# A new order of 48 unit steps and 76 row steps in a pairwise-interaction tower, with two split table look-ups, weight loads tied to the gathers, and all couple copies on ScalarE

### What is the reference?

```python
e = jnp.stack([tbl_n[ids[:, n]] for n in range(32)], axis=1)   # (512, 32, 64), shortened: one line per table
row_idx, col_idx = np.triu_indices(32, k=1)                    # 496 pairs
p, q = e[:, row_idx, :], e[:, col_idx, :]
z = jnp.einsum('bpe,fpe,bpf->bp', p, kernel, q)                # kernel (64, 496, 64)
h = jnp.concatenate([z, dense_ctx], axis=1)                    # (512, 512)
h = jnp.maximum(h @ W_top1 + b_top1, 0.0)                      # 512 -> 512
h = jnp.maximum(h @ W_top2 + b_top2, 0.0)                      # 512 -> 256
y = h @ W_top3                                                 # 256 -> 1
```

### Which lines change?

In `WORK` there are 76 row steps and 48 unit steps instead of 72 and 52: the unit of couple 7 with the first four gathered couples becomes four row steps. ScalarE sums 26 units instead of 31, GpSimd 15 instead of 16, VectorE 7 instead of 5. Before couple 8 arrives there are 28 steps, all row steps, instead of 24 row steps and 3 unit steps.

Couples 7 to 15 are copied from PSUM to `x_t` by ScalarE instead of VectorE. The table pair of couple 1 is split into three bfloat16 parts, as that of couple 3 was already. Each 512 KB chunk `q` of the pair weights is loaded only when the `q`-th gathered couple has landed; the dense layers' weights come after all of them.

```diff
-SPLIT_FROM = 2
+SPLIT_FROM = 1
@@
-UNITS = [(7, 0), (8, 0), (9, 0), (10, 0), (11, 0), (11, 4), (12, 0), (12, 4), (13, 0), (13, 4), (14, 0),
-         (14, 4), (15, 4)]
+UNITS = [(8, 0), (9, 0), (10, 0), (11, 0), (11, 4), (12, 0), (12, 4), (13, 0), (13, 4), (14, 0), (14, 4),
+         (15, 4)]
@@
-WORK = ("01r23rrr4rrr+++rr5rrrrr++++6rrrrrr+7rsrsd+rr+8srsr+rdss++9rrss+rrsrr+rArsrr+rsdrB+++srrsr+Crsrs+rs"
-        "sgr+Drrsrr+rrgEsrr+rrs+rggrs+Frsggr+rsgr+sggrs+rsrg+srrrg+gsrg+rsgs+rrst+gdgd")
+WORK = ("01r23rrrr+4rrrr5+rrr+++rr6rrrr++++rr7rrrrr++rrr8rssd++rrdr++9rsrsr+rrrAsd++rss+rrdrBsr++rrsrCrrsd+"
+        "++rsrrrDsrs+rrsr+rgrEgsgg+rrsrs+rgrFrssg+rgsgr+rrsg+gsrrg+srsr++grsgstrgg++rrdd")
@@
-SPLIT_AT = (0, 4)
-SPREAD_AT = (None, HOT_CHUNKS // 2, None)
+SPLIT_AT = {6: (1, 0), 8: (1, 1), 16: (2, 0), 20: (2, 1)}
+SPREAD_AT = (None, HOT_CHUNKS // 4, None)
+COLLECTED_BEHIND = (3, 6, 10, CHUNKS - 1)
@@
-DVE_COPIES = 7
+DVE_COPIES = 16
@@ bank_of
-            return z_ps[:, :] if c == HOT[1] else t_ps[:, :]
+            return z_ps[:, :] if c in HOT[1:] else t_ps[:, :]
@@ block.sync
-            for q in range(1, HOT_AT):
-                load_k(q)
-
-            sp.wait_ge(hot_used, HOT_CHUNKS * len(HOT))
-            for q in range(HOT_AT, CHUNKS):
-                load_k(q)
...
+            for q in range(1, CHUNKS):
+                sp.wait_ge(gathered[min(q, len(GATHERED)) - 1], 16 * 2 * BTILES)
+                if q == HOT_AT:
+
+                    sp.wait_ge(hot_used, HOT_CHUNKS * len(HOT))
+                load_k(q)
+                if q in COLLECTED_BEHIND[:-1]:
+                    collect(COLLECTED_BEHIND.index(q))
@@ match
+                    if made in SPLIT_AT:
+                        split(*SPLIT_AT[made])
@@ look_up
-                if c >= 2:
-                    wait_x(c - 1)
+                if n >= 2:
+
+                    wait_x(HOT[n - 1])
@@ sum_round
+                if q == 0:
+
+                    wait_x(HOT[-1])
```

More of the change, by code:

```diff
@@ L349, in _, with collect @@
             load_table(sp, 5)
-            for q in range(1, HOT_AT):
-                load_k(q)
-            sp.wait_ge(hot_used, HOT_CHUNKS * len(HOT))
-            for q in range(HOT_AT, CHUNKS):
-                load_k(q)
[L356 to L364, removed]
+            def collect(i):
+                c = list(INSIDE)[i]
                 newest = max(INSIDE[c])
@@ L371, in _ @@
                     sp.wait_ge(x_ready_late, newest - DVE_COPIES + 1)
-                if i > 0:
+                if i == 0:
+                    sp.wait_ge(hot_used, HOT_CHUNKS * len(HOT))
+                else:
                     last_inside = NUMBER[STEPS.index((list(INSIDE)[i - 1], None))]
@@ L381, in _ @@
                                      ).then_inc(mixed_in, 16)
+            for q in range(1, CHUNKS):
+                sp.wait_ge(gathered[min(q, len(GATHERED)) - 1], 16 * 2 * BTILES)
+                if q == HOT_AT:
+                    sp.wait_ge(hot_used, HOT_CHUNKS * len(HOT))
+                load_k(q)
+                if q in COLLECTED_BEHIND[:-1]:
+                    collect(COLLECTED_BEHIND.index(q))
+            sp.dma_start(dense_sb, dense_rows).then_inc(dense_in, 16)
+            for g in range(BLOCKS):
+                sp.dma_start(w1_sb[:, g, :], w1[:, g, :]).then_inc(weights_in, 16)
+                sp.dma_start(w2_sb[:, g, :], w2[:, g, :]).then_inc(weights_in, 16)
+            for dst, src in ((b1_sb[:, :], b1), (b2_sb[:, :], b2), (w3_sb[:, :, :], w3)):
+                sp.dma_start(dst, src).then_inc(weights_in, 16)
+            collect(len(INSIDE) - 1)
             sp.wait_ge(y_ready, 1)
@@ L468, in match @@
                     made = n * HOT_CHUNKS + c
-                    if made >= HOT_SLOTS:
-                        dve.wait_ge(hot_used, made - HOT_SLOTS + 1)
                     if made == 0:
@@ L480, in match @@
                         continue
+                    if made in SPLIT_AT:
+                        split(*SPLIT_AT[made])
                     if c == 0:
                         dve.wait_ge(hot_ids_copied, n + 2)
-                    if n >= SPLIT_FROM and c in SPLIT_AT:
-                        split(n, SPLIT_AT.index(c))
+                    if made >= HOT_SLOTS:
+                        dve.wait_ge(hot_used, made - HOT_SLOTS + 1)
                     columns, spread = (one_hot, hot_ids) if n < SPLIT_FROM else (one_hot_bf16, hot_ids_f16)
```

### Where does the old version spend its time?

How to read it: one execution, slowest core, us unless ns; L and a number is a source line. 1 busy time by engine, 2 the same in 40 slices (tenths; PEclk the granted TensorE clock), 3 DMA queues, 4 the chain that set the end, 5 groups by cost and what they waited for, 6 DMA issues and landing times.

```text
span 214.8 us, 3839 instructions
## 1 busy us (share of the span) xinstructions
PE 206.8 (96%) x1068; PEld 77.9 (36%) x1068; DVE 173.3 (81%) x176; ACT 134.3 (63%) x1013; POOL 153.1 (71%) x206
## 2 busy tenths in 40 slices
PE   7899699997999999999999999999999999999994
PEld 6233353333233333233333323333333332344441
DVE  2995819691999999999999999999999999971000
ACT  3214211101029899999999999669899987940313
POOL 4777877777777777777777777988888888880000
PEclk9999999999999999999999999999999999999999
DMA  5999129999111321111321111004000000000000
GB/s 159 262 353 376 31 72 311 376 374 220 39 24 33 74 74 26 34 24 26 79 77 26 27 30 26 15 0 99 0 3 2 0 2 5 0 0 0 0 0 0
DMA packets 9737, 17.61 MB, mean 82 GB/s; under 512 B 2947, under 2 KB 3591, under 8 KB 9717
## 3 DMA queue, kind: packets, MB, share of 16 engines
q1 hardware_dynamic: 6388, 13.96, 20.4%
q0 software_dynamic: 3328, 3.41, 7.5%
HBM read 15.27 MB, written 0.00 MB: 71 GB/s over the span
## 4 chain that ended last, share of the span: by engine, by line
PE 71%; POOL 15%; issue 6%; DMA 4%; DVE 2%; ACT 0%; DVEq 0%
PE bil L663 22%; PE bil L684 21%; POOL x_rows L310 15%; PE z_ps L699 13%; PE bil L745 5%; PE bil L775 3%; DMA x_rows<-tbl_dram,ids_sb 3%; PE t_ps L624 2%; PE bil L675 2%; PE bil L767 2%; DVE prod L512 1%; DMA ids_sb<-ids_dram 1%; PE z_ps L759 1%; ACT prod L446 0%; DVE x_t L529 0%
## 5 line engine op out<-in xcount | busy, mean ns | idle before, releaser
L427 ACT ACTIVATE turned<-turned 128x64 f32<-128x64 f32 x496 | 118.5, 241 | 18.2 <-DVE turned L501 18.1
L310 POOL DMA_INDIRECT x_rows<-tbl_dram,ids_sb x104 | 101.0, 971 | 32.3 <-issue 31.4
L427 ACT ACTIVATION_READ_ACCUMULATOR turned<-turned 128x1 f32 x496 | 92.8, 187 | 0.0
L512 DVE TENSOR_TENSOR prod<-bil,x_t 128x1024 f32<-128x1024 f32 x68 | 80.1, 1215 | 12.1 <-PE bil L684 11.8
L684 PE MATMUL bil<-x_t,k_sb 64*128 64x512 f32 x272 | 69.0, 613 | 0.9 <-ACT x_t L416 0.9
L501 DVE TENSOR_TENSOR turned<-bil,x_rows 128x1024 f32<-128x1024 f32 x52 | 61.7, 1215 | 0.2
L325 POOL TENSOR_TENSOR turned<-turned 128x512 f32<-128x512 f32 (+4 forms) x80 | 48.7, 609 | 5.4 <-DVE turned L501 0.4
L663 PE MATMUL bil<-k_sb,x_t 64*128 64x512 f32 x208 | 51.7, 604 | 0.2 <-DVE x_t L529 0.2
L684 PEld LDWEIGHTS bil<-x_t,k_sb 64*128 64x128 f32 x272 | 23.5, 185 | 38.4 <-issue 22.3
L699 PE MATMUL z_ps<-prod,pick 128*32 128x512 f32 x288 | 36.5, 601 | 0.0
L663 PEld LDWEIGHTS bil<-k_sb,x_t 64*128 64x128 f32 x208 | 18.8, 186 | 28.2 <-issue 13.6
(11 more groups left out here) (53 smaller groups left out, 78.9 us busy)
## 6 DMA issues: line engine op xcount, KB each, us to landing
k_sb<-kpairs_dram SPq DMA_DIRECT2D x16, 512.0 KB, 8.5
late<-x_t SPq DMA_DIRECT2D x16, 128.0 KB
x_rows<-tbl_dram,ids_sb POOLq DMA_INDIRECT x104, 2.5
late<-tbl_dram SPq DMA_DIRECT2D x6, 224.0 KB
late<-w_dram SPq DMA_DIRECT2D x4, 256.0 KB
w_sb<-w_dram SPq DMA_DIRECT2D x4, 128.0 KB
late<-dense_rows_dram SPq DMA_DIRECT2D x1, 256.0 KB, 3.7
late<-tbl_dram SPq DMA_DIRECT2D x6, 26.0 KB
```

The costliest lines, as they stand in the source:

```text
L310: nc.gpsimd.indirect_dma_start(x_rows[:, c, n, half * EMB:(half + 1) * EMB], None, tables[2 * k + half], bass.IndirectOffsetOnAxis(ap=ids_ ...
L427: last = nc.scalar.activation(products, products, COPY, accum_out=z_turned[block - ROW_BLOCKS + 1][:, b, row:row + 1])
L512: nc.vector.tensor_tensor(prod[:, k % PROD_SLOTS, :, :], bil[:, g % BIL_SLOTS, :, :], x, MULT).then_inc(prod_done, 1)
```

### How fast was the old version?

| what | value |
|---|---|
| median of 3 runs | 216.82 us |
| time of the profiled execution | 216.6 us |
| its span in the profile | 214.8 us |
| TensorE matmul busy | 206.8 us (96%) |
| VectorE busy | 173.3 us (81%) |
| ScalarE busy | 134.3 us (63%) |
| GpSimd busy | 153.1 us (71%) |
| granted TensorE clock | 1.0 throughout |

### What did the forecast say?

The prediction took the gathers as the bound up to about 68 us and VectorE after it. Terms: -2.5 us opening, -2.6 VectorE, +2 TensorE's rounds and late copies, about -3 us: 213.7 us, between 210.5 and 217.6.

### What happened to the run time?

Slower: a run takes 0.74% more time than it did.

The changed kernel takes 218.66 us (six runs, 218.58 to 218.69) against 216.91 us for the kernel before in the same comparison: ratio 1.0074, 95% interval 1.0053 to 1.0096. It is slower by 1.75 us, where 213.7 us was forecast. The profiled span is 216.8 instead of 214.8 us.

The account below looks back on a forecast made before the run.

Parts of the forecast that it names:

- the opening: Before about 68 us: TensorE follows the gathers; earlier arrivals and one more step done gain 2 to 3 us.
- the shorter look-up of couple 1: Before 68 us: the split look-up of couple 1 takes 5.4 instead of 7.3 us.
- paced weights: Before 68 us: weight loads kept out of the gathers' way let couple 6 arrive some 4 us earlier.
- VectorE after couple 8: After 68 us: VectorE is the tighter engine and has net 2.6 us less to do, if TensorE can follow.
- The copies' term: After 68 us: VectorE loses eight copies of 0.6 to 0.68 us, 5 us in all.
- The order's term: After 68 us: VectorE gains two more unit sums, each as long as a multiplication, 2.4 us.
- TensorE's two rounds: After 68 us: two more sum rounds on TensorE cost 1.0 us each, 2.0 us more.
- Late copies: After 68 us: ScalarE copies queue behind sums of about 4 us and hold TensorE up now and then; no separate size.
- The strongest case for the other side: After 68 us: TensorE is the real limit, VectorE's relief is worth nothing, ending at 219 us; chance of slower 0.13.

### Why was the prediction wrong?

The forecast was 213.7 us and the kernel took 218.66. About half of the miss lies before couple 8 is transposed (forecast some 2 us earlier than before, measured 0.45 us later) and about half after it.

**The main cause of the slower kernel is the split of couple 1's tables, through the gathers.** The prediction took the opening as following the gathers (the row look-ups that GpSimd issues one by one), took their rate as fixed and booked the shorter look-up of couple 1 and the paced weights as a gain of 2 to 3 us. That step failed. With the split VectorE makes couple 1's eight one-hot matches (comparisons of the ids with the row numbers) with 16-bit input and output, right ahead of couple 3's eight; in the kernel after all sixteen stand between 13.65 and 22.4 us, and in that time two gathers take 2.42 us each instead of about 1.0, where the kernel before has one such gather. The 17th gather starts 1.74 us later than before (27.25 against 25.51 us; 0.14 us of it was there at the first gather), and the later ones about as much, up to the last of couple 8, which is issued at 65.95 instead of 64.28 us and lands 2.42 us later. The chain of work that ended last runs through the gathers up to that one. Couple 8 is transposed at 68.41 instead of 67.96 us: a loss of 0.45 us in place of a gain. With couple 1 alone looked up in float32 again, no gather takes over 1.39 us, TensorE waits for none of them, couple 8 is transposed at 66.68 us and the kernel takes 216.91 us instead of 218.66, level with before (ratio 0.9995, 0.9984 to 1.0007). With both splits kept and only the ids float32, the long gathers vanish too, and it takes 217.36 us. The split saved TensorE 1.9 us of look-up (7.3 to 5.4 us) where TensorE had time to spare: it waited 2.0 us for gathers.

How the matches lengthen a gather is known in part. It takes matches from 16-bit to 16-bit, as the kernel with float32 ids shows. But couple 1's own eight lie beside gathers of 0.97 and 1.28 us; the two of 2.42 us begin in the last 0.4 us of a group of matches and run over a subtract of 1.21 us into the next group of couple 3's. The same subtract and matches of couple 3 are in the kernel whose couple 1 is looked up in float32, and there the gather over them takes 1.19 us. So the split may do its harm by moving couple 3's work against the gathers and not by its own matches; what decides between 1.19 and 2.42 us stays open.

The Trainium skill, in "SBUF — State Buffer", section "SBUF: two separate sides", says that a VectorE instruction in a two-port performance mode holds the port pair that it shares with GpSimd, so that GpSimd cannot write the descriptors of a DMA of its own queue. The gathers of 2.42 us beside groups of 16-bit matches agree with that; those of 0.97 and 1.28 us beside eight such matches back to back show little of it. The page names float32 copies from SBUF to SBUF as a trigger too. No such copy was tried against the gathers here; beside the float32 matches, about 0.67 us each and back to back, most gathers took 1.02 instead of 0.94 us, so those hardly held them up.

**Paced weights** (each chunk of the pair weights loaded only when a further couple has landed). The prediction expected couple 6 some 4 us earlier. It came at 48.47 instead of 51.12 us, 2.6 us earlier even with the held-up gathers, and at 47.10 us without the split, which is the 4 us. The mechanism was right: before, the last gather of couple 6, issued at 44.26 us, took 6.82 us to land; in the kernel after, issued at 45.97 us, it is transposed 2.5 us later. On top of the new order alone, pacing and split together gain 2.9 us; with the split of couple 1 taken back couple 8 comes 1.7 us earlier still. Pacing was not taken out by itself. The new order needs that gain: alone it reaches couple 8 at 71.50 us, 3.5 us later than the old one.

**VectorE after couple 8.** The prediction took VectorE as the tighter engine there, with eight copies off it (5 us) and two unit sums on it (2.4 us). The copies' term was nearly right: moving them to ScalarE shortens the stretch from 125.3 to 121.1 us, 4.2 us. The order's term was mis-sized: the new order alone lengthens the stretch from 119.4 to 125.3 us, 5.9 us instead of 2.4. Of this, 2.7 us is work, near the 2.4 forecast: behind couple 8's arrival VectorE has seven sums in the new order and four in the old, three more and not two, and one multiplication less. The other 3.2 us was left out: the order makes VectorE wait. It idled 0.35 of 119.4 us before and 3.56 us with the new order alone, and 4.1 us in the kernel after. That is the second step that failed: the prediction took all of VectorE's relief as time gained, less 2 us for TensorE, and had no term for this idle time. A cluster such as `d+++` is one such place: TensorE does three rounds (2.7 us) while VectorE has nothing to multiply, for 1.6 us, and the deferred sum `d` then keeps a PSUM slot from TensorE for 1.0 us. With that one cluster taken apart the stretch was 0.9 us shorter in the profiled execution; the kernel took 218.31 us, too near 218.66 to decide by itself. The other idle places were not tried.

**TensorE's two rounds.** The prediction added 2 us for them beside VectorE's gain. TensorE's busy time from couple 8 on is 119.40 us before and 119.76 us after, with 637 matmul instructions both times: one of the two rounds is done before couple 8, and the other stands against one step less behind it. So the record shows 0.4 us there and not 2. Modelled ends make this figure soft.

**Late copies.** ScalarE makes some copies late, up to 4.9 us behind the transposes, but in the kernel after they hold TensorE up little, and moving them back costs 4.6 us. The strongest case for the other side was a TensorE limit that makes VectorE's relief worthless, at 219 us. By its own terms (2 us for the rounds, nine copies at half a microsecond, 2.5 us gained in the opening) it comes to 220.8 us, so that the stated time is close to the measured one is luck. Its mechanism does not hold: the relief was worth 4.2 us after couple 8.

In sum, step by step from 216.91 us: the new order alone adds 9.3 us (226.20), the paced weights and the split together take off 2.9 (223.29), the copies on ScalarE 4.6 (218.66). Without the split of couple 1 the change comes out even: it reaches couple 8 1.3 us earlier than before and needs 1.6 us more from there to the last step.

### What carries over to other kernels?

Where GpSimd issues gathers and the path follows them, look at what VectorE's instructions in a fast 16-bit form do to the length of each gather beside them, and compare the start of the n-th gather in both traces; here a delay was handed on to every later one. In this kernel the order of work and the engine that makes the copies are one choice: with the copies put back on VectorE it loses 4.6 us, with the old order put back 14 us, a part of them at TensorE's lower clock. In a stretch where two engines look full, an order that bunches work for one of them can make the other idle: here 3.2 of the 5.9 us that the new order adds after couple 8.

### What did the runs show of the hardware that was not expected?

A gather issue on GpSimd takes 0.94 us alone, mostly 1.02 us beside float32 matches of VectorE (also with bfloat16 output), and 0.97 to 2.42 us where matches from float16 to bfloat16 run; in the kernel with the old order put back one took 3.21 us. In the runs without long gathers a single one of 1.39 or 1.40 us remained early on, beside float32 work. The faster match (0.41 instead of about 0.68 us) is the one with the long gathers. The effect depends on the placing: the same eight matches of couple 3 lengthened one gather to 2.41 us in the kernel before and none beyond 1.19 us in the kernel that looks couple 1 up in float32 and differs from the kernel after in that alone. TensorE's clock fell behind long waits: with the old order put back, after a wait of 5.3 us for a ScalarE copy, the granted clock was 0.50 from 89.8 to 93.5 us and 1.0 again from 96 us on.
